# Earlier preparation of runs in the first edge layer, the mixer's keys moved there, and its node groups spread over the second layer

## The edit

Layer 1 gets the layout that layer 2 has: the small products of a run's preparation share one PSUM bank and go by the same 16 steps. They start at tile 8 of the run; the steps that rest on the weights (`weigh`, the rescaling factor, `spread_scale`) stay at the run's end. The PSUM banks that this frees hold the keys' part of the mixer, a class of its own now, whose slots come every five tiles of layer 1 and no longer behind each of the first 64 tiles of layer 2. Its results `qk` and `ko` live on into layer 2. There the groups begin at tile 8 and not 64, come each 58 tiles and not 50, and take a hidden slice every 4 tiles and not 3. Slots of the edge tiles that hold no edge gather a row of their own partition's choosing, where all of them gathered row 1562 before; that takes a few more VectorE operations in the sort.

```diff
@@ build
-        with ExitStack() as layer:
-            acc = alloc(layer)("acc1", [P, NT, C + HEADS1])
+        acc = g("acc", [P, NT, C + HEADS1])
+        with ExitStack() as layers:
+            mix = alloc(layers)
+            k["mix_qk"], k["mix_ko"] = mix("mix_qk", [P, NT, QKS]), mix("mix_ko", [QK + 1, C])
             edge_layer(nc, a, 1, HEADS1, C + HEADS1, k, k["ed1"], acc, table1, alloc, sems, dst_row, side, mixed)
...
@@ sort_phase
-                own.did(dve.tensor_scalar(src16[:], src_raw, -float(MID), None, ALU.add))
-                own.settle()
+                own.did(dve.tensor_scalar(far[:], src_raw, float(MID), None, ALU.is_ge))
+                link(dve.tensor_scalar(src16[:], src_raw, -float(MID), None, ALU.add))
+                link(dve.tensor_tensor(src16[:], src16[:], far[:], ALU.add))
...
-                own.did(dve.tensor_scalar(k["src_col"][:], ps_src[:, 0:TILES], float(MID), None, ALU.add))
+                own.did(dve.tensor_scalar(above[:], ps_src[:, 0:TILES], 0.0, None, ALU.is_gt))
+                own.did(dve.tensor_scalar(vacant[:], ps_src[:, 0:TILES], 0.0, own_row[:, 0:1], ALU.is_equal, ALU.mult))
+                own.settle()
+                link(dve.scalar_tensor_tensor(above[:], ps_src[:, 0:TILES], float(MID), above[:], ALU.add, ALU.subtract))
+                link(dve.tensor_tensor(k["src_col"][:], above[:], vacant[:], ALU.add))
@@ edge_layer
         if wide:
-            ps_x, ps_ed, ps_s, ps_m = pt("ps_x"), pt("ps_ed"), pt("ps_s"), pt("ps_m")
...
-            at_x, at_find, at_ends, at_carry, at_most, at_scale = 1, 2, 3, 5, 7, 10
-            at_max, at_chain, at_join, at_logits, at_old = 2, 4, 6, 8, 9
-            mixer = None
+            ps_run, ps_ed = pt("ps_run"), pt("ps_ed")
+            m, z = P, P + KH
+            mixer = MixerKeys(nc, a, k, sb, s, pt, side)
...
-        STEP = K - 1 - at_scale
+        at_x, at_find, at_ends, at_carry, at_most, at_scale = 6, 1, 8, 10, 12, 15
+        at_max, at_chain, at_join, at_logits, at_old = 7, 9, 11, 13, 14
+        STEP = K - 1 - at_scale - (6 if wide else 0)
...
+                        if wide and i == K + LAG - 1 and c + 1 < RUNS:
+                            old_less(c + 1)
...
-                        if i == (K - 1 if wide else STEP + at_x) and c + 1 < RUNS:
+                        if i == STEP + at_x and c + 1 < RUNS:
                             flatten_x(c + 1)
-                        if i == max(STEP + at_old, K - 1 if wide else 0) and c + 1 < RUNS:
+                        if i == (K - 1 if wide else STEP + at_old) and c + 1 < RUNS:
                             weigh(c + 1)
...
-                    if step == at_scale:
+                    if step == at_scale and not wide:
                         spread_scale(c)
...
+                        if wide and i == K - 1 and c + 1 < RUNS:
+                            spread_scale(c + 1)
@@ MixerKeys (new, holds the keys' part of Mixer)
+    EVERY = 5
...
+    def dve_slot(self, dve, own, tile):
+        t, between = divmod(tile, self.EVERY)
+        if between:
+            return
@@ Mixer
-    BEGIN, PITCH = 64, 50
+    BEGIN, PITCH, SPACE = 8, 58, 4
+    LAST = 27 + SPACE * (FM - 1) + 2
...
-            if 24 <= step < 24 + 3 * FM and (step - 24) % 3 == 0:
-                f = (step - 24) // 3
+            if 24 <= step < 24 + self.SPACE * FM and (step - 24) % self.SPACE == 0:
+                f = (step - 24) // self.SPACE
...
-            if 27 <= step < 27 + 3 * FM and (step - 27) % 3 == 0:
-                f = (step - 27) // 3
+            if 27 <= step < 27 + self.SPACE * FM and (step - 27) % self.SPACE == 0:
+                f = (step - 27) // self.SPACE
```

More of the change, by code:

```diff
@@ L160, in build @@
         sort_phase(nc, a, k, alloc, sems, lo_row, dst_row, table1, side)
-        with ExitStack() as layer:
-            acc = alloc(layer)("acc1", [P, NT, C + HEADS1])
+        acc = g("acc", [P, NT, C + HEADS1])
+        with ExitStack() as layers:
+            mix = alloc(layers)
+            k["mix_qk"], k["mix_ko"] = mix("mix_qk", [P, NT, QKS]), mix("mix_ko", [QK + 1, C])
             edge_layer(nc, a, 1, HEADS1, C + HEADS1, k, k["ed1"], acc, table1, alloc, sems, dst_row, side, mixed)
             between_layers(nc, a, k, acc, alloc, sems, table2)
[L165 to L168, removed]
+            edge_layer(nc, a, 2, 1, C + 2, k, k["ed2"], acc[:, :, 0:C + 2], table2, alloc, sems, dst_row, side, mixed)
+        experts(nc, a, k, acc, alloc, sems, mixed, out)
 def sort_phase(nc, a, k, alloc, sems, lo_row, dst_row, table1, side):
@@ L232, in sort_phase @@
         unmarked, filled, late = (spare[0:TR, x * 512:(x + 1) * 512] for x in range(3))
+        above, vacant = (spare[:, x * 512:x * 512 + TILES] for x in range(2))
+        own_row = sb("own_row", [P, 1])
         dst_out = sb("dst_out", [TR, 4 * P], BF16)
@@ L372, in _ @@
                 own.did(dve.memset(ones16[:], 1.0))
+                own.did(dve.tensor_scalar(own_row[:], iota_col[:], float(N // P), -float(MID), ALU.mult, ALU.add))
                 for q in range(QUAD):
@@ L940, in _ @@
                     sp.dma_start(dst_b[:], dst_rows[c:c + 1, :].to_broadcast([P, K * P])).then_inc(dst_in, 16)
-                    if mixer and c == 0:
+                    if c == 0:
                         mixer.sp_loads(sp)
@@ L1067, in prepare @@
                         old_top(c)
+                        if not wide:
+                            old_less(c)
                 def onehot(t):
@@ L1098, in add @@
                     dve.tensor_tensor(at, at, ps_o[t % OUTS][:, 0:W], ALU.add).then_inc(S["added"], 1)
-                if mixer:
-                    mixer.dve_start(dve)
+                mixer.dve_start(dve)
                 dve.wait_ge(S["acc_zero"], 1)
@@ L1123, in _ @@
                             prepare(c + 1, i - STEP)
-                        if mixer and i < K:
+                        if wide and i == K + LAG - 1 and c + 1 < RUNS:
+                            old_less(c + 1)
+                        if i < K:
                             mixer.dve_slot(dve, own, t)
@@ L1164, in _ @@
                         message(c * K + i)
-                        if i == (K - 1 if wide else STEP + at_x) and c + 1 < RUNS:
+                        if i == STEP + at_x and c + 1 < RUNS:
                             flatten_x(c + 1)
-                        if i == max(STEP + at_old, K - 1 if wide else 0) and c + 1 < RUNS:
+                        if i == (K - 1 if wide else STEP + at_old) and c + 1 < RUNS:
                             weigh(c + 1)
[L1169 to L1172, removed]
+                        mixer.act_slot(act, c * K + i)
+                mixer.act_end(act)
             @block.tensor
@@ L1261, in _, with __init__ @@
                             prepare(c + 1, i - STEP)
-                        if mixer:
-                            mixer.pe_slot(pe, c * K + i)
-class Mixer:
-    BEGIN, PITCH = 64, 50
[L1272 to L1276, removed]
-        self.xg = sb("mix_xg", [P, 2, GT, C + 1])
[L1278 to L1284, removed]
+                        if wide and i == K - 1 and c + 1 < RUNS:
+                            spread_scale(c + 1)
+                        mixer.pe_slot(pe, c * K + i)
+class MixerKeys:
+    EVERY = 5
+    def __init__(self, nc, a, k, sb, s, pt, side):
+        self.nc, self.a, self.k, self.side = nc, a, k, side
+        self.qk, self.ko = k["mix_qk"], k["mix_ko"]
+        self.xg = sb("mix_xg", [P, 2, GT, C + 1])
+        self.wx, self.wv, self.wo = (sb("mix_" + n, [P, CC, C])[:] for n in ("wx", "wv", "wo"))
+        self.u, self.mask, self.A = (sb("mix_" + n, [QK, C])[:] for n in ("u", "mask", "A"))
         self.qm = sb("mix_qm", [P, NT, MH])
@@ L1287, in __init__ @@
         self.kmax, self.kc, self.diag = sb("mix_kmax", [P, QK]), sb("mix_kc", [QK, 1]), sb("mix_diag", [QK, QK])
-        self.qT, self.ko = sb("mix_qT", [QK + 1, GT * P]), sb("mix_ko", [QK + 1, C])
         self.AT, self.kvr = sb("mix_AT", [P, CC, QK]), sb("mix_kvr", [QK, 1])
[L1290 to L1293, removed]
+        bank = pt("ps_up")
+        self.up, self.dn = (bank[:, 0:C], bank[:, C:2 * C]), (pt("ps_dn"),)
         names = ("zeroed", "w_in", "blk_in", "um_in", "valid", "kmax", "kmax_turned", "diag", "kmax_b", "less", "exp", "ek", "summed",
-                 "a", "a_turned", "at", "prod", "ko", "q_turned", "qT", "attn", "fx", "var", "std", "hn", "turned", "hnT", "up", "gelu", "down",
-                 "sum", "out", "x_in", "stored")
+                 "a", "a_turned", "at", "prod", "ko")
         self.S = {n: s("mix_" + n) for n in names}
@@ L1299, in __init__ @@
         self.groups = [range(t, min(t + GT, NT)) for t in range(0, NT, GT)]
-        self.loads = 12
-    def at(self, t):
-        return [(g, t - self.BEGIN - self.PITCH * g) for g in range(len(self.groups))]
+        self.loads = 3
     def sp_loads(self, sp):
-        a, S, side, nc = self.a, self.S, self.side, self.nc
-        def chunks(w):
```

(179 more changed lines are left out.)

100 lines of the change are left out of this document (6 added, 94 removed).

## The computation

```python
xn = _layernorm(x, axis=-1)
x = x + gnn(xn) + mix(xn)        # two GAT layers; one slice-attention and MLP block
x = x + ffn(_layernorm(x))       # top 2 of 8 experts
# GAT layer, 4 heads of 64 in layer 1 and 1 head of 256 in layer 2
e = leaky_relu(es[src] + ed[dst]);  m = segment_max(e, dst);  w = exp(e - m[dst])
out = segment_sum(h[src] * (w / segment_sum(w, dst)[dst]), dst) + b
# mix: 8 heads, 4 slices a head
q = softmax(xm @ Wq, -1);  k = softmax(xm @ Wk, over the nodes);  v = xm @ Wv
attn = (q @ (k.T @ v)) @ Wo + bo;  fx = attn + xn
mix = gelu(layernorm(fx) @ W1 + b1) @ W2 + b2 + fx      # 256 -> 1024 -> 256
```

## The kernel as it stood

| | before |
|---|---|
| time, median of 3 | 2173.88 us |
| profiled execution | 2171.07 us |
| its span | 2169.3 us |
| TensorE matmul busy | 1602.1 us (74%) |
| VectorE busy | 1361.4 us (63%) |
| ScalarE busy | 670.3 us (31%) |
| GpSimd busy | 1022.5 us (47%) |
| gathers, L949, 840 of them | 828.2 us busy |

### Its profile

The page is one execution under the profiler, slowest core; times in us unless marked ns, Lnnn a source line. Parts: engine busy times, 40 slices in busy tenths (PEclk is TensorE's granted clock), DMA queues, the critical chain, the costliest instruction groups (busy, mean ns, idle before and its releaser), DMA issues. The chain is left out here.

```text
span 2169.3 us, 30058 instructions
## 1 busy us (share of the span) xinstructions
PE 1602.1 (74%) x8230; PEld 1065.5 (49%) x8230; DVE 1361.4 (63%) x4055; ACT 670.3 (31%) x2201; POOL 1022.5 (47%) x1024
## 2 busy tenths in 40 slices
PE   6577886147778677765448798888978885599996
PEld 6455662124445444443324464655646554466654
DVE  8797779447777778668456646467464668632322
ACT  2223430044746547455300111112111122233332
POOL 3001210377777777730377755456455510055553
PEclk9799997566776767667757787878978877599998
DMA  4212210244444444440545433434334433733332
GB/s 120 74 56 79 97 63 1 88 122 123 123 140 122 131 134 123 139 52 20 190 139 162 142 96 114 116 89 133 96 113 116 95 36 107 256 62 57 54 57 30
DMA packets 112588, 220.38 MB, mean 102 GB/s; under 512 B 30943, under 2 KB 73102, under 8 KB 112302
## 3 DMA queue, kind: packets, MB, share of 16 engines
q0 software_dynamic: 53952, 133.20, 25.6%
q1 hardware_dynamic: 45224, 72.14, 9.6%
q10 hardware_dynamic: 13254, 13.12, 2.0%
HBM read 190.85 MB, written 28.47 MB: 101 GB/s over the span
## 5 line engine op out<-in xcount | busy, mean ns | idle before, releaser
L949 POOL DMA_INDIRECT rows_h<-table,src_col x840 | 828.2, 986 | 606.2 <-PE ps_o L1253 216.9
L1253 PE MATMUL ps_o<-rows_h,to_dst 128*128 128x260 f32 (+1 forms) x1680 | 639.3, 504 | 130.3 <-DVE acc L1098 65.5
L1098 DVE TENSOR_TENSOR acc<-acc,ps_o 128x260 f32 (+1 forms) x840 | 355.2, 423 | 254.7 <-PE ps_o L1253 200.2
L1253 PEld LDWEIGHTS ps_o<-rows_h,to_dst 128*128 128x128 f32 x1680 | 357.1, 241 | 290.2 <-issue 143.5
L1158 ACT ACTIVATE rows_h<-rows_h 128x64 f32<-128x64 f32 x1260 | 301.9, 332 | 0.0
L1080 DVE TENSOR_SCALAR to_dst<-iota_row,dst_col,weight 128x128 f32<-128x128 f32 x420 | 141.7, 353 | 18.9 <-issue 11.8
L1914 POOL DMA_INDIRECT out<-add,into_i x56 | 88.4, 1578 | 106.5 <-DVE add L2071 92.6
L1074 DVE TENSOR_SCALAR to_dst<-iota_row,dst_col 128x128 f32<-128x128 f32 x420 | 121.3, 302 | 15.4 <-issue 11.0
L1513 ACT ACTIVATE mix_gT<-ps_up,mix_b_col 128x512 f32<-128x512 f32 (+1 forms) x56 | 36.0, 643 | 238.8 <-PE ps_up L1605 238.8
L2193 PE MATMUL ps_xt<-ffn_w,add 128*128 x224 | 108.1, 605 | 0.7 <-ACT add L2121 0.7
L1605 PE MATMUL ps_up<-mix_hnT,mix_w 128*128 128x512 f32 (+1 forms) x224 | 107.4, 607 | 0.0
(11 more groups left out here) (507 smaller groups left out, 2713.3 us busy)
## 6 DMA issues: line engine op xcount, KB each, us to landing
dst_b<-dst_row SPq DMA_DIRECT2D x28, 960.0 KB, 5.3
rows_h<-table,src_col POOLq DMA_INDIRECT x840, 2.9
lo_b<-lo_row SPq DMA_DIRECT2D x20, 640.0 KB, 4.0
ffn_w<-in_L_ffn_W SPq DMA_DIRECT2D x2, 4096.0 KB, 21.2
mix_xg<-xn_rows ACTq DMA_DIRECT2D x12, 514.0 KB, 4.3
table<-tabrow POOLq DMA_DIRECT2D x25, 130.0 KB, 2.6
table<-tabrow SPq DMA_DIRECT2D x25, 129.0 KB, 2.4
xn_rows<-by_run POOLq DMA_DIRECT2D x5, 642.5 KB, 5.0
```

Of the source, the lines that this page charges most:

```text
L949: pool.indirect_dma_start(rows[:, t % ROWS, :], None, table, bass.IndirectOffsetOnAxis(k["src_col"][:, t:t + 1], 0)).then_inc(gathered[t / ...
L1098: dve.tensor_tensor(at, at, ps_o[t % OUTS][:, 0:W], ALU.add).then_inc(S["added"], 1)
L1253: pe.matmul(ps_o[t % OUTS][:, 0:W], to_dst[:, t % RING, :], rows[:, t % ROWS, :], start=True, stop=True).then_inc(S["summed"], 1)
```

## Measured

The edit cost 0.94% of the run time.

The changed kernel takes 2196.59 us (median of 4 runs, 2190.31 to 2197.43) against 2174.16 us before: a ratio of 1.0094, 95% interval 1.007 to 1.0117. It is 22 us slower; 2138 us was forecast.

What follows compares the result with a forecast made beforehand. Gathers were taken to bound the first layer, TensorE the second under the mixer's groups. 2173.9 - 35 (second layer) - 3 (first layer's end) + 2 (index arithmetic) = 2138 us, 8 times in 10 between 2112 and 2160.

Steps and rivals of the forecast that it cites:

- What bounds the first layer: First edge layer: the gathers set the pace, 1.28 us each; thirty take 38.4 us against 39.1 us between two transposes.
- preparing a run six tiles earlier: First edge layer: shortens no run, only fills stalls that end in waiting for the same gathers.
- The end of the first layer: After the first layer's last gather: the only place there where earlier preparation can gain, taken as 3 us.
- The mixer's keys: Keys moved to the first layer: small work over 315 tiles, slack on every engine but GpSimd, 0 us.
- The second layer: Under the mixer's groups TensorE is the limit; one full group less behind tile 91 saves 36 us, 35 kept.
- The 2 us for the index arithmetic: In the sort: the added index arithmetic costs about 2 us.
- The way to the other side that was named: First layer: keys' VectorE operations and waits delay 420 gathers 0.1 us each, 42 us, giving 2180 us; slower by over 0.3%: 0.05.

## Afterwards

### Why the prediction was wrong

**What bounds the first layer: right before the change, wrong after it.** The prediction had the gathers set the pace, at 1.28 us each and 39.1 us a run. (A run is thirty edge tiles; while one goes through TensorE, the weights of the next are prepared in steps between its tiles.) They did, in the kernel before: TensorE waited 62.2 us in all for gathered values to transpose. It then reasoned that preparing a run six tiles earlier shortens no run and only fills such stalls, and put no cost on the new order of steps. That is the step that failed. A bound by gathers only says that there is slack, here 62.2 us over 13 runs or 4.8 us a run, and nothing of how much of it a new schedule uses up. The changed kernel's runs take 43.9 us and not 39.6, 52.0 us over the layer, and from 603 us on its gathers themselves wait, 55 in 78 us and not 61.

**The main cause.** The change did not only move the preparation; it reordered it. The block search (small products that look up each edge's destination value), five steps of work for TensorE, came to stand ahead of the chain of scans and carries, which is mostly VectorE's, where it had stood beside it. In a measured search stretch TensorE is busy 9.27 of 10.20 us and VectorE 4.18; in the chain behind it VectorE is busy 10.75 of 12.90 us. In the mean of 13 runs the five tiles with the search take 12.2 us, the same five without it 6.1 us, and the tiles behind them give back only 2.2 us when the chain has no search beside it. Moving only the search beside the chain again, one number in the changed kernel, gives 2148.3 us, a ratio of 0.9881 (0.9864 to 0.9897) to the kernel before, against 1.0094 (1.007 to 1.0117) for the changed kernel. The layer's pace falls from 43.9 to 39.9 us a run. Over 13 runs TensorE is then busy 395.4 us and not 419.5 for the same work (1377 and 1375 products in the trace), at a granted clock of 0.73 and not 0.69, and idle 123.5 us and not 150.7: the order costs it about as much in slower products as in waits.

**Not the early place.** With the long order begun six tiles later the kernel still took 2190.5 us; with the short old order begun six tiles early, 2149.0 us. Early preparation as such brought no gain either: the kernel with the old schedule restored and everything else kept took 2142.0 us, a ratio of 0.9887 (0.9871 to 0.9904). The kernel before took 2168.45 us beside these three. The number of steps is not the cost: the kernel with only the search moved keeps all 16.

**Part of it is one wait.** The search began one step after VectorE starts the comparison that it reads, and TensorE stood 2.4 us ahead of it in one measured run, 1.4 us of them up to the end of that comparison; the mean of 13 runs is 2.75 us. Asking for it one step later left 1.6 us of the wait, took the run from 43.9 to 42.6 us and the kernel to 2179.9 us: about a third of the 4.0 us. One of the five search steps came beside the chain by it, so the wait's own share is not shown.

**Order on the engines.** The Trainium skill, page PSUM — Partial Sum Buffer, section Engine vs sequencer instructions, says that VectorE's and ScalarE's queues are strict FIFO and that matmuls start and complete in program order. The trace agrees for TensorE: the next tile's products began 0.79 us after the search did, and not in the 2.42 us for which TensorE stood waiting ahead of it. The Trainium skill, page Perfetto Trace Analysis, section Optimization Strategy, advises to interleave stretches whose busiest engine differs; the run in which only the search was moved agrees, with 4.0 us a run.

**The end of the first layer: wrong.** Earlier preparation was to gain 3 us behind the last gather, and they did not come. From the last gather's start to the last addition's start it took 53.0 us before and 69.3 us after. The ring of gathered tiles was full when the gathers ended: 60 tiles were still to be added, and 41 before.

**The mixer's keys: 0 us, right only where there is slack.** With the old schedule restored and the keys in the first layer, the gathers of layer 1 spanned 543.7 us against 539.3 and the additions 535.7 against 537.0. In the new schedule the additions spanned 592.9 us with the keys there, and 582.3 us without them and without the shared PSUM bank and the vacant slots' new rows: 11 us for the three together, from one profiled execution each.

**The second layer: mechanism right, size near.** 35 us were to be saved by having one full group of the mixer's node tiles less behind tile 91, while tile 91 itself came no later. From the layer's first addition to that of tile 91 it took 150.9 us before and 150.8 after; from there to the last addition 558.2 and 528.5. So the additions span 679.3 us against 709.1, 29.8 us less. In the kernel with the old first layer they span 674.0 us, 35 us less, and over all six kernels with this second layer the saving is 27.0 to 38.2 us. The 2 us for the index arithmetic measured 2.3 us.

**The way to the other side that was named: near in size, another cause.** It gave 2180 us, by the keys' long VectorE operations and waits delaying each gather of the first layer by 0.1 us. From gather to gather it did take 0.085 us more (575.0 us in all against 539.3). But the new order alone, without the keys, lengthened the gathers to 564.2 us, and with the keys and the search beside the chain they took 544.9 us. Nor was a gather itself slower: 953 ns in the median before and after, and 986 and 985 ns in the mean. The gathers were held by the full ring.

### What to carry to other kernels

When one engine sets the pace, write down how much slack the others have per period (here 4.8 us in 39.6) and cost the new order of steps against it, also where the change looks like a mere move. Try steps that load different engines side by side: here five search steps of TensorE ahead of a chain of VectorE used up the slack and cost 4.0 us a run more, and beside it they cost next to nothing (39.9 us a run against 39.5 with the old schedule). A change of several parts deserves one run for each: here a gain of 26 us and a loss of 43 us, each measured by itself, were hidden in a sum of +22. The two do not add up exactly; the rest may be the 11 us above or scatter.

### What the runs showed of the hardware

A tile's pair of products took 0.68 us where the granted clock was 1.00 and 1.20 to 1.21 us in stretches of about 0.5, which are the 2.4 and 1.2 GHz levels. In one run of the changed kernel, whose search begins at 783.9 us, the clock is 0.96 in the 7 us up to the search, in which TensorE is busy 4.60 us and idle for the last 2.4 us, and 0.52 in the search stretch, with its gaps of 0.46 us; the 13 runs of layer 1 have 0.69 against 0.71 before, and 0.73 with the search beside the chain. The Trainium skill, page TensorE: Matmul & The Clock Gate, section What's actually happening, says that the clock is released by how busy the array has been; the trace agrees in that the clock fell right behind the 2.4 us in which TensorE stood. By the profile TensorE was then busy for 9.27 of 10.20 us at the lower level. Of the 51.3 us that 13 runs lose by the search ahead of the chain, 24.2 us are longer busy time and 27.1 us idle time, but no run here held the clock while the order changed, so what the clock alone costs is not shown. The change of the vacant slots' row was not run by itself either. It is in the kernel with the old schedule restored (2142.0 us), whose gathers took 543.7 us against 539.3, so it shows no gain there.
